# L1 convolution: shifted copies by DMA replaced by planes spread with matmuls and nine row-tiled taps

### What does this kernel compute?

```python
x = x + _L0_conv_ref(_gn(x), ...)      # dynamic 3x3 convolution, kernels mixed per image
x = x + _L1_conv_ref(_gn(x), ...)      # quantised 3x3 convolution, below
x = x + _L2_conv_ref(_gn(x))           # 28x28 DCT over rows, then columns
x = x + _L3_conv_ref(_gn(x), ...)      # attention, 4 heads, 784 tokens

# _L1_conv_ref: 64 input channels in 4 groups of 16
wq_p = lsq(relu(wg_t), s_w, 0, 3); wq_n = lsq(relu(-wg_t), s_w, 0, 3)
psum_p = vconv(xg_t, wq_p); psum_n = vconv(xg_t, wq_n)       # 3x3, padding 1, one per group
out = sum_g lsq(psum_p, s_p, -128, 127) - sum_g lsq(psum_n, s_n, -128, 127)
```

### What was edited?

The 32 shift DMAs and the warm-up matmuls before L1 go. The high and low parts are stored without padding; 8 matmuls a pair with 0/1 matrices place them in PSUM, each 16-channel group on its own 32 rows (16 of the high part, 16 of the low); copies by ScalarE (pair 0) or VectorE (pair 1) write them as padded float16 planes. One convolution step is now a half image: nine taps, each of four matmuls of 32 rows and 128 outputs, one on each row group, each into a bank of its own. That is 288 matmuls in place of 96. ScalarE rounds 32 pieces of 392 columns in place of 16 of 784. Pair 0's four steps use two sets of banks; the four of pair 1 share one set, and pair 0's L2 stands between them. The statistics of pair 1 after L1 are taken by themselves. TensorE makes the sums of pair 1 after pair 0's L2 and before the q, k and v products; VectorE clips pair 1's second image after pair 0's final normalisation, and adds the sums of pair 1 after that. Pair 1's L2 then follows as before. The weights of L1 are quantised in one go on 128 rows, after the second L0 taps are taken.

```diff
-W1_ROWS = GC * 3 * 2
-W1_COLS = NG * 3 * 128
+W1_COLS = 9 * 128
...
-        w1_raw = part([W1_ROWS, NG, 3, 128])
-        split1 = [part([128, 2, HP * WP], F16) for _ in range(2)]
-        shifted = [[part([128, NG, HP * WP], F16) for _ in range(2)] for _ in range(2)]
+        w1_raw = part([128, 9, 128])
+        inv_sw = part([128, 1])
+        l1_from = cut[0]
+        split1 = [part([128, 2, T], F16) for _ in range(2)]
+        planes = [part([128, HP * WP], F16) for _ in range(4)]
...
+        def interior(a):
+            return a.rearrange("p (y x) -> p y x", y=HP)[:, 1:1 + H, 1:1 + W].rearrange("p (c y) x -> p c y x", c=2)
+        def spread_out(p, im):
+            bank = SPREAD_BANKS[p][im]
+            return ps[:, bank:bank + 2, 0:CH].rearrange("p c (y x) -> p c y x", x=W)
...
-        WARM = {"before the taps": 12, "before L0": 8, "before L1": 10, "before L2 of the second pair": 10, "before q and k": 8}
-        COLUMN_BANKS = 0, 6
-        STATS = {"0": (0, NP), "10": (0, 1), "11": (1, 2), "20": (0, 1), "30 and 21": (0, NP), "40": (0, 1),
-                 "31": (1, 2), "41": (1, 2)}
+        WARM = {"before the taps": 12, "before L0": 8, "before L2 of the second pair": 10, "before q and k": 8}
+        L2_BANKS = (2, 0, 2, 0), (6, 4, 6, 4)
+        SPREAD_BANKS = (0, 2), (4, 6)
+        SUM_BANKS = 0, 4
+        def set_bank(n, g):
+            return g + (0 if n in (1, 3) else 4)
+        STATS = {"0": (0, NP), "10": (0, 1), "11": (1, 2), "20": (0, 1), "30": (0, 1), "40": (0, 1),
+                 "21": (1, 2), "31": (1, 2), "41": (1, 2)}
...
-            def shift_step(p):
-                for im in range(2):
-                    for g0 in range(0, NG, 2):
-                        for k, ready in enumerate((s_high, s_low)):
-                            if im == 0 and g0 == 0:
-                                sp.wait_ge(ready, p + 1)
-                            for g in range(g0, g0 + 2):
-                                src = split1[p][im * C + g * GC:im * C + (g + 1) * GC, k, :]
-                                over = bass.AP(src.tensor, src.offset, [list(src.ap)[0], [1, 3], [1, FLAT]])
-                                sp.dma_start(shifted[p][im][k * 3 * GC:(k + 1) * 3 * GC, g, 0:FLAT],
-                                             over).then_inc(s_shift[p][im][g], 16)
-            for p in range(NP):
-                shift_step(p)
...
             def high(p):
                 act.wait_ge(s_xn1, p + 1)
-                nc.scalar.activation(
-                    split1[p][:, 0, :].rearrange("p (y x) -> p y x", y=HP)[:, 1:1 + H, 1:1 + W],
-                    xn1[:, :].rearrange("p (y x) -> p y x", y=H), ACT.Copy).then_inc(s_high, 1)
+                nc.scalar.activation(split1[p][:, 0, :], xn1[:, :], ACT.Copy).then_inc(s_high, 1)
+            def planes1(p):
+                for im in range(2):
+                    act.wait_ge(s_spread[p], im + 1)
+                    nc.scalar.activation(interior(planes[2 * p + im]), spread_out(p, im), ACT.Copy).then_inc(s_planes[p], 1)
...
-            def quantise(p):
-                for u in range(2 * NG):
-                    if (p, u) == (1, 6):
-                        roots("20")
-                    act.wait_ge(s_l1_conv, 8 * p + u + 1)
-                    if 8 * p + u >= 4:
-                        act.wait_ge(s_clipped, 8 * p + u - 3)
-                    nc.scalar.activation(halves(whole[u % 4]), two(2 * (u % 2)), ACT.Copy,
-                                         scale=ratio[:, u % NG:u % NG + 1]).then_inc(s_rounded, 1)
-            for p in range(NP):
-                quantise(p)
+            def quantise(n):
+                for g in range(NG):
+                    unit = NG * (n // 2) + g
+                    act.wait_ge(s_l1_conv, NG * n + g + 1)
+                    if n % 2 == 0 and unit >= 4:
+                        act.wait_ge(s_clipped, unit - 3)
+                    at = n % 2 * CH
+                    nc.scalar.activation(whole[g][:, at:at + CH], ps[:, set_bank(n, g), 0:CH], ACT.Copy,
+                                         scale=ratio[:, g:g + 1]).then_inc(s_rounded, 1)
...
+            quantise(0)
+            high(1)
+            for n in range(1, 5):
+                quantise(n)
+            roots("20")
             copy2(0, x_t, 0)
+            quantise(5)
             rows2(0)
             copy2(2, row_t, 0)
-            roots("30 and 21")
+            quantise(6)
+            roots("30")
+            quantise(7)
             roots("40")
+            act.wait_ge(s_prepared, 2)
+            take_high(0)
+            take_high(1)
+            roots("21")
+            for of in range(2):
+                act.wait_ge(s_rest_low, of + 1)
+                nc.scalar.activation((q_parts, k_parts)[of][:, 1, :], rest[of][:, :], ACT.Copy).then_inc(s_mid, 1)
             copy2(0, x_t, 1)
-            act.wait_ge(s_prepared, 2)
-            for p in range(NP):
-                n = 3 * p
-                for of in range(2):
-                    if p >= 1:
-                        for stored in s_stored[of]:
-                            act.wait_ge(stored, 16 * p)
-                    take_high(n + of)
-                if p == 0:
-                    rows2(1)
-                for of in range(2):
-                    act.wait_ge(s_rest_low, 4 * p + of + 1)
-                    nc.scalar.activation((q_parts, k_parts)[of][:, 1, :], rest[of][:, :], ACT.Copy
-                                         ).then_inc(s_mid, 1)
-                if p == 0:
-                    copy2(2, row_t, 1)
-                    roots("31")
-                act.wait_ge(s_ones, 1)
-                take_v(n + 2, place_of(n + 2), 2 * p)
-                if p == 0:
-                    roots("41")
-                    act.wait_ge(s_affine, NP)
-                    nc.scalar.activation(xs[1][:, :], xp(1), ACT.Identity, bias=col(shift3, 1), scale=col(scale3, 1)
-                                         ).then_inc(s_tokens, 1)
+            act.wait_ge(s_ones, 1)
+            take_v(2, place_of(2), 0)
+            rows2(1)
+            copy2(2, row_t, 1)
+            roots("31")
+            roots("41")
+            act.wait_ge(s_affine, NP)
+            nc.scalar.activation(xs[1][:, :], xp(1), ACT.Identity, bias=col(shift3, 1), scale=col(scale3, 1)
+                                 ).then_inc(s_tokens, 1)
+            for of in range(2):
+                for stored in s_stored[of]:
+                    act.wait_ge(stored, 16)
+                take_high(3 + of)
+            for of in range(2):
+                act.wait_ge(s_rest_low, 4 + of + 1)
+                nc.scalar.activation((q_parts, k_parts)[of][:, 1, :], rest[of][:, :], ACT.Copy).then_inc(s_mid, 1)
+            take_v(5, place_of(5), 2)
...
-            def l1_conv(p, u):
-                im, g = divmod(u, NG)
-                pe.wait_ge(s_shift[p][im][g], 32)
-                if 8 * p + u >= 2:
-                    pe.wait_ge(s_rounded, 8 * p + u - 1)
-                elif u == 1:
-                    pe.wait_ge(s_x_l0, NP - 1)
-                for c in range(2):
-                    for y in range(3):
-                        top = (y + c * HC) * WP
-                        rhs = shifted[p][im][0:W1_ROWS, g, top:top + HC * WP].rearrange("p (y x) -> p y x", x=WP)[:, :, 0:W]
-                        last = nc.tensor.matmul(ps[:, 2 * (u % 2) + c, 0:CH], w1[0:W1_ROWS, g, y, :], rhs,
-                                                start=(y == 0), stop=(y == 2))
-                last.then_inc(s_l1_conv, 1)
+            def spread_planes(p):
+                pe.wait_ge(s_spread_ready, 1)
+                pe.wait_ge(s_high, p + 1)
+                pe.wait_ge(s_low, p + 1)
+                if p == 0:
+                    pe.wait_ge(s_x_l0, 1)
+                else:
+                    pe.wait_ge(s_rounded, 3 * NG)
+                for im in range(2):
+                    bank = SPREAD_BANKS[p][im]
+                    at = im * (128 + GC)
+                    for c in range(2):
+                        for k in range(2):
+                            first = at + (GC if k == 0 else 0)
+                            last = nc.tensor.matmul(ps[:, bank + c, 0:CH], spread[:, first:first + 128],
+                                                    split1[p][:, k, c * CH:(c + 1) * CH], start=(k == 0), stop=(k == 1))
+                    last.then_inc(s_spread[p], 1)
+            def l1_conv(n):
+                p, im, c = n // 4, n // 2 % 2, n % 2
+                if n == 0:
+                    pe.wait_ge(s_x_l0, NP)
+                if n < 4:
+                    pe.wait_ge(s_planes[0], 1 if n == 0 else 2)
+                    if n >= 2:
+                        pe.wait_ge(s_rounded, NG * (n - 1))
+                else:
+                    pe.wait_ge(s_planes[1], 2)
+                    if n >= 5:
+                        pe.wait_ge(s_rounded, NG * n)
+                for tap in range(9):
+                    y, dx = divmod(tap, 3)
```

(201 more changed lines are left out.)

7 lines of the change are left out of this document (2 added, 5 removed).

### What did one profiled run look like?

How to read it: one execution, slowest core, us unless ns; L and a number is a source line. 1 busy time by engine, 2 the same in 40 slices (tenths; PEclk the granted TensorE clock), 3 DMA queues, 4 the chain that set the end, 5 groups by cost and what they waited for, 6 DMA issues and landing times.

```text
span 262.2 us, 4163 instructions; the slowest of 8 cores (260.0 to 262.2 us)
## 1 busy us (share of the span) xinstructions
PE 214.0 (82%) x1522; PEld 101.2 (39%) x1522; DVE 187.1 (71%) x482; ACT 139.0 (53%) x199; POOL 28.4 (11%) x35
## 2 busy tenths in 40 slices
PE   0399995998968681958599999999999999989651
PEld 0395443443758581326233233333333333322110
DVE  4589977329296566897979788997899886823136
ACT  1279113757411524062546667565676666878562
POOL 7000000000032000237000000000010020700200
PEclk9999999999995957697989999999999999999995
DMA  6910008991000169802305500086500720007301
GB/s 171 289 36 4 0 2 127 134 137 25 2 11 0 61 184 197 170 0 87 102 1 113 105 1 2 3 175 58 20 4 3 23 11 0 2 5 23 71 1 61
DMA packets 7916, 15.89 MB, mean 61 GB/s; under 512 B 2552, under 2 KB 6072, under 8 KB 7768
## 3 DMA queue, kind: packets, MB, share of 16 engines
q1 hardware_dynamic: 7896, 15.62, 33.2%
HBM read 8.87 MB, written 3.21 MB: 46 GB/s over the span
## 4 chain that ended last, share of the span: by engine, by line
PE 50%; DVE 24%; issue 10%; DMA 6%; ACT 4%; POOL 2%; SPq 1%; POOLq 1%; DVEq 0%; ACTq 0%
PE ps L1033 25%; PE ps L1133 10%; PE ps L961 4%; DVE arena L1537 4%; DMA par<-par_in 3%; DMA arena<-k_dram 3%; PE ps L976 2%; PE ps L1128 2%; DVE arena L1533 2%; DVE bn L1270 2%; DVE arena L1394 2%; PE ps L901 1%; PE ps L1024 1%; SPq L454 1%; PE ps L1027 1%
## 5 line engine op out<-in xcount | busy, mean ns | idle before, releaser
L851 ACT ACTIVATE arena<-ps 128x768 f32<-128x768 f32 (+1 forms) x96 | 75.3, 823 | 36.6 <-PE ps L1033 36.1
L1537 DVE TENSOR_REDUCE arena<-ps 128x1 f32<-128x392 f32 x164 | 84.2, 560 | 14.4 <-PE ps L1033 13.0
L1033 PE MATMUL ps<-arena 112*128 112x392 bf16 (+2 forms) x384 | 82.3, 342 | 10.4 <-DMA arena<-k_dram 5.7
L1033 PEld LDWEIGHTS ps<-arena 112*128 112x128 bf16 (+1 forms) x384 | 31.9, 99 | 71.9 <-DVE arena L1537 29.0
L1133 PE MATMUL ps<-arena 128*32 128x400 f32 (+1 forms) x384 | 41.7, 507 | 0.3 <-ACT arena L851 0.3
L961 PE MATMUL ps<-arena 96*128 96x392 f16 x96 | 17.4, 328 | 3.4 <-ACT arena L733 1.5
L666 ACT ACTIVATE root<-tot 128x1 f32<-128x1 f32 (+1 forms) x8 | 1.6, 203 | 34.2 <-DVE tot L1286 34.2
L1533 DVE TENSOR_REDUCE arena<-ps 128x2 f32<-128x784 f32 x18 | 16.4, 965 | 4.1 <-PE ps L1033 4.1
L733 ACT ACTIVATE arena<-ps,arena 128x784 int16<-128x784 f32 x16 | 14.5, 914 | 6.0 <-PE ps L961 5.5
L639 POOL TENSOR_TENSOR arena<-arena 128x784 f32<-128x784 f32 x3 | 5.5, 1845 | 105.2 <-DMA arena<-arena 105.2
L933 PE MATMUL ps<-arena 128*64 128x392 f32 x96 | 16.3, 494 | 0.4 <-issue 0.4
(11 more groups left out here) (155 smaller groups left out, 209.0 us busy)
## 6 DMA issues: line engine op xcount, KB each, us to landing
arena<-arena SPq DMA_DIRECT2D x32, 84.2 KB, 2.6
arena<-k_dram SPq DMA_DIRECT2D x8, 196.0 KB
arena<-q_dram SPq DMA_DIRECT2D x8, 196.0 KB
q_dram<-arena SPq DMA_DIRECT2D x6, 196.0 KB, 2.5
k_dram<-arena SPq DMA_DIRECT2D x6, 196.0 KB, 2.4
arena<-k_dram SPq DMA_DIRECT2D x4, 294.0 KB
arena<-q_dram SPq DMA_DIRECT2D x4, 294.0 KB
arena<-w_in SPq DMA_DIRECT2D x1, 1152.0 KB, 11.6
```

The costliest lines, as they stand in the source:

```text
L851: nc.scalar.activation(probs[f % 2][:, 2 * pair:2 * pair + 2, 0:Q_COLS[c]], two(2 * place, Q_COLS[c]), ACT.Exp).then_inc(s_taken, 1)
L1033: return nc.tensor.matmul(to[0:rows, :], stationary, moving, start=start, stop=stop)
L1537: v.tensor_reduce(mx[img % 2][:, c, unit:unit + 1], ps[:, max_bank(n + c), 0:CH], AX.X, ALU.max).then_inc(s_max_taken, 1)
```

### How fast was the old version?

| what | value |
|---|---|
| two timed runs | 264.49 and 276.16 us (median 270.32) |
| profiled execution | 264.04 us, span 262.2 us on the slowest core |
| spans of the cores, mean granted TensorE clock | 260.0 to 262.2 us, 0.936 to 0.954 |
| TensorE matmul busy | 214.0 us (82%) |
| VectorE busy | 187.1 us (71%) |
| ScalarE busy | 139.0 us (53%) |
| L733, ScalarE, 128x784 from PSUM | 16 of 914 ns, 14.5 us |
| L743, ScalarE, 112x384 from PSUM | 4 of 490 ns |
| L1418 to L1422, VectorE, last weights of L1 | end at 32.43 us, L0's sum (L1437) begins at 32.46 us |

### Faster or slower?

Slower: a run takes 6.7% more time than it did.

The changed kernel takes 282.34 us (median of 11 runs), the kernel before 264.36 us (10 runs) measured beside it: ratio 1.0665, 95% interval 1.0623 to 1.0706. Two of the 11 and three of the 10 were slow executions with a lower granted clock on some cores; the ratio leaves them out (means 281.9 and 264.3), and by it the change costs 17.6 us. The profiled execution's span is 280.9 us against 262.2 us, with a mean granted TensorE clock of 0.903 to 0.913 on the cores against 0.936 to 0.954.

A forecast was written before the change was run, and what follows sets the result against it. From 42 to 106 us the prediction took a chain through three engines, each in program order, to bound the kernel. VectorE's lateness for the scores outweighed the gains: net 264.3 + 7 = 271 us, range 262 to 280.

The forecast's parts named there:

- the direction and the route: Whole kernel: slower, 271 us, through late pair 1 normalisation delaying VectorE's score reductions; chance 0.53 of slower by over 2%.
- pair 1's normalisation: Ahead of pair 1's L2: moves from 78.80 to about 95 us.
- the start of L1: After L0: without transfers, L1 needs only eight spreading matmuls and a copy, starting at about 40.3 us instead of 42.40.
- the step: L1 convolution on TensorE: 36 matmuls estimated at 2.4 us, where twelve matmuls took 2.15 us.
- own way to the other side: L1: full row-tile overlap, 1.5 us a step, alternation 3.6 us shorter, L0 addition 1.8 us earlier; about 262 us in all.
- the size of the delay: At the first score matmul: VectorE busy until near 113 us, scores began at 105.21; net 7 us later.
- pair 0's addition: End of pair 0's L1: moves from 59.09 to about 53.5 us.
- the end of pair 0's L2: Before pair 0's final normalisation: ends near 74 us, as before.
- VectorE free: Before the score reductions: pair 1's L2 and statistics end near 113 us, and VectorE cannot reduce scores until then.
- The alternation of pair 1: Pair 1's L1 on one bank set, alternating with ScalarE and L2: 4 x 4.2 us from about 58.5 us.
- The products and transfers: After pair 0's final normalisation: k ends about as before, part transfers lose 3 us to VectorE's added work.

### Why was the prediction right in its mechanism and too small in its size?

The events that carry it, in us from each span's start, with the median times. "Woven": pair 1's last L1 steps stand between the steps of pair 0's L2. "Late tail": pair 1's last clips, sums, addition and statistics stand behind pair 0's final normalisation. "Warm-ups" are matmuls whose results nobody uses, put where TensorE would wait.

| kernel | pair 1's L1 addition | pair 1 normalised for L2 | first score reduction | time |
|---|---|---|---|---|
| before | 71.24 | 78.80 | 106.13 | 264.36 |
| after | 95.25 | 103.62 | 124.26 | 282.34 |
| new L1, old order | 71.16 | 78.81 | 104.88 | 263.08 |
| the same, two warm-ups less | 71.40 | 79.01 | 106.32 | 264.65 |
| old L1, late tail | 89.00 | 97.37 | 118.49 | 280.03 |
| woven L1, old tail | 87.06 | 91.50 | 118.30 | 277.15 |
| after, 120 warm-ups | 91.71 | 100.09 | 119.45 | 279.96 |
| after, 76 warm-ups | 89.43 | 97.80 | 116.76 | 276.23 |

**The main cause** is the order, not the new convolution. Pair 1's second half of L1 is done among pair 0's L2, and its last clips and sums after pair 0's final normalisation; pair 1's addition moves from 71.24 to 95.25 us, and VectorE, which runs in program order, can't reduce the first scores before pair 1's last statistics: 124.26 instead of 106.13 us. With the changed L1 put back in the old order the kernel took 263.08 us, 1.2 us less than the kernel before; with the old L1 and the late tail alone it took 280.03 us, 15.8 us more. The weaving alone cost 12.9 us. The two overlap: together they cost 17.6, not 12.9 + 15.8 = 28.7. Both of these kernels lack the two warm-ups of the kernel before, which were worth 1.6 us in the old order.

**Right: the direction and the route.** The prediction was slower, 271 us, because pair 1's normalisation would come at about 95 us and VectorE would be late for the scores. VectorE was late in just this way: in the kernel after TensorE fills six banks with scores and waits 5.87 us for it. The chain of waits in the kernel after runs from pair 1's planes and first steps (59 to 69 us) through the rest of pair 0's L2 and its final normalisation (to 86), then pair 1's clips, sums, addition, statistics and L2 (86 to 118) and its last statistics (to 124). But 282.34 us lies above the range of 262 to 280 us.

**Right: the start of L1.** It was put at 40.3 us without transfers, from 42.40; it was 40.66.

**Wrong, in the other direction: the step.** Thirty-six row-tiled matmuls were estimated at 2.4 us, by a row of the attention with 66 ns for each matmul of 32 output columns. They took 1.71 us at 2.4 GHz, 47.5 ns each; a single 392-column matmul of the old L1 took 2.15 / 12 = 179 ns, 3.8 times as long. The prediction's own way to the other side was full overlap at 1.5 us for the step and about 262 us in all. The step came near that, and the time did not follow: the delay lay in the waits between the steps and behind them. The Trainium skill ("TensorE: Matmul & The Clock Gate", Part 3, packing small matmuls) gives 3.07 times for four row groups at 512 columns; the trace here shows more, at 392.

**The step that failed: the size of the delay.** The sum had the first score reduction 7 us late and added that to 264.3; it came 18.1 us late (124.26 instead of 106.13). Link by link: pair 0's addition was put at about 53.5 us and came at 55.97; the end of pair 0's L2 at about 74, and its addition began at 77.80; pair 1's normalisation at about 95, and came at 103.62; VectorE free at about 113, and it was at 124. Four terms were too small or absent:

- *The granted clock.* The sum has no lower clock anywhere. The 32 matmuls of the sums took 4.52 and 5.25 us, at a mean granted clock of 0.62 and 0.53; they took 2 x 1.52 = 3.04 in the kernel before, and 2.84 when kept warm. Pair 1's first two steps took 2.76 and 3.13 us instead of 1.71. With 76 warm-ups in the waits the first reduction came at 116.76 us, 7.5 us earlier, and the kernel took 276.23 us, 5.4 us less by the ratios to the kernel before. The kernel before had shown it: a mean granted clock of 0.66 between 76 and 86 us, round a wait of 3.04 us.
- *The alternation of pair 1.* Its four steps with their roundings were put at 4 x 4.2 = 16.8 us from 58.5; they ran from 61.24 to 83.85 us, 22.6 us. The matmuls took 9.3 us (2.76 + 3.13 + 1.71 + 1.71, against 9.6 in the sum) and the roundings 8.1 (against 7.2). The other 5.2 us are waits that the sum put at nothing: after the second step ScalarE rounds 2.1 us late (71.42 instead of 69.32), after the third 1.5 and after the fourth 1.2, since in its program order copies of pair 0's L2 or the root of its statistics come first; the remaining 0.4 us are the hand-over back to TensorE. With the 76 warm-ups the four still took 21.1 us (59.31 to 80.45). Not all of this was paid at the end: VectorE came to clip the last rounding only at 86.26 us.
- *The products and transfers.* The k product was to end about as before and the transfers to be 3 us late. The q and k products began at 92.67 us instead of 84.49, and the first transfers of k back were issued at 106.61 instead of 95.03, 11.6 us late. In the kernel after, pair 1's L2 and statistics hid this; with the weaving alone it was what the scores waited for (5.97 us, until 117.39).
- *The GpSimd collision.* A one-column VectorE instruction of pair 1's statistics took 1.76 us instead of 0.16, since it now fell on a GpSimd addition (below). That is 1.6 us in the same chain, also in the kernel with 76 warm-ups.

These overlap and do not add up. The warm-ups gave back 7.5 of the 11 us by which VectorE came free later than forecast; of the 3.8 us left (116.76 against 113) the collision is 1.6, and the rest was not taken apart. No run removed the collision or the waits of the alternation. One row was misread: 105.21 us is the first score matmul, and the reductions began at 106.13; from there 113 gives the 7 us that were added.

### What carries over to other kernels?

A cheaper stage gains nothing by itself: on engines that run in program order, look for the last statistics or copies that must be issued ahead of the next long stage, and follow both halves of the work to that point. Filling waits of one half with steps of the other pays only if the other half has slack; here 24.8 us of delay at pair 1's normalisation met about 2.5 us of it (VectorE was through with pair 1's statistics at 103.57 us and reduced first at 106.13 in the kernel before); another 4 us came back because pair 1's L2 and last statistics took 20.7 us instead of 24.8. Where an engine has to serve both halves, list what its program order puts ahead of each instruction that the other engine waits for. Price each short burst of matmuls behind a wait of some microseconds at both clocks, since a new wait costs its length and the low clock behind it.

### What did the runs show of the hardware?

**Row groups run at once nearly in full.** Thirty-six matmuls of 32 rows, 128 outputs and 392 columns, four row groups in turn, each with its weights loaded and each into its own bank: 1.71 us. That is 190 ns for each round of four, where one 96-row matmul of 392 columns took 179 ns in the kernel before. So the four groups ran together, and the loads were nearly hidden.

**A small VectorE instruction can take ten times its time beside GpSimd.** The timeline of the kernel after:

```profile
98.92 1.84 POOL L614 TENSOR_TENSOR x<-x,arena 128x784 f32<-128x784 f32 x1
99.02 1.76 DVE L1303 SCALAR_TENSOR_TENSOR gmean<-dev,mv 128x1 f32<-128x1 f32 x1
```

The same instruction takes 0.16 us in the other statistics. Here it ends when GpSimd does (100.78 against 100.76 us), and it happened in the same way with the old L1 and the late tail (1.76 us, GpSimd 1.84 us). In the kernel before the same GpSimd addition fell into a wait of VectorE. The Trainium skill ("SBUF — State Buffer", Terms, shared port pair) says that the two engines lock a port pair for a whole instruction and the loser blocks; this trace agrees.

**The clock fell behind waits of a few microseconds, and much of the next burst ran at 1.2 GHz.** After 2.49 us of waiting the sums of pair 0 took 4.52 us, at a mean granted clock of 0.62; with 10 warm-ups in that wait they took 2.84 us, at 1.00. After 0.65 and 0.95 us of waiting the steps of pair 0 still took 1.71 us each. The warm-ups have their own price: sized too long, 120 of them left the kernel at 279.96 us, 3.7 us above the 76.
